# Cross attention on one core: where the weighing waits for the turned probabilities, and the place of the squares and sums of key units in the order of ScalarE and VectorE

### What does this kernel compute?

```python
q = (hidden_states @ Wq + bq).reshape(b, s, NH, HD)    # 16 heads of 128
k = (encoder_hidden_states @ Wk + bk).reshape(b, se, NKV, HD)   # 4 key heads, se = 1601
v = (encoder_hidden_states @ Wv + bv).reshape(b, se, NKV, HD)
q = _rmsnorm(q, qn_w)
k = _rmsnorm(k, kn_w)
scores = jnp.einsum('bhsd,bhed->bhse', q, k) * scale + attention_mask
probs = softmax(scores, axis=-1)
out = jnp.einsum('bhse,bhed->bhsd', probs, v)
return out.reshape(b, s, NH * HD) @ Wo
```

### What does the change do?

Two edits, both in `cross_stage`. On PE, `mix` waits for a group's low half at the part that first uses one of its tiles: for j = 2 at part 0 (tile 8), for j = 3 at part 3 (tile 12). On ACT `squares`, and on DVE `sum_squares`, move to an earlier place in the slot: ahead of the copies of turned probabilities, keys, values and queries. No instruction is added or left out, and all tables of slots stay as they are.

```diff
             def mix(i, m, x):
+                for j in range(DJ, SLOTS):
+                    if x == part_of[G * j]:
+                        pe.wait_ge(t_dve, d_count[t_index["probs", (i, 2 * m + 1, j)]])
                 if x == 0:
-                    pe.wait_ge(t_dve, d_count[t_index["probs", (i, 2 * m + 1, SLOTS - 1)]])
                     if pair(i, m) >= 2:
                         pe.wait_ge(of_ready, pair(i, m) - 1)
...
                 i, h = divmod(t - BND, PERIOD)
+                if t in raw_at:
+                    squares(raw_at[t])
                 if t in probs_at:
                     probs_hi(*probs_at[t])
...
-                if t in raw_at:
-                    squares(raw_at[t])
                 if t in exp_at:
                     exp(*exp_at[t])
...
                 if t in raw_at:
                     raw_rows(raw_at[t])
+                if t in sum_at:
+                    sum_squares(sum_at[t])
                 if t in probs_at:
                     probs_lo(*probs_at[t])
...
-                if t in sum_at:
-                    sum_squares(sum_at[t])
                 if t in weigh_at:
                     reciprocals(*weigh_at[t])
```

### Where does the old version spend its time?

How to read it: one execution, slowest core, us unless ns; L and a number is a source line. 1 busy time by engine, 2 the same in 40 slices (tenths; PEclk the granted TensorE clock), 3 DMA queues, 4 the chain that set the end, 5 groups by cost and what they waited for, 6 DMA issues and landing times. The chain is left out here.

```text
span 3279.2 us, 65100 instructions
## 1 busy us (share of the span) xinstructions
PE 2883.2 (88%) x21844; PEld 2019.7 (62%) x21844; DVE 2264.7 (69%) x6594; ACT 1812.3 (55%) x4159; POOL 1867.9 (57%) x1779
## 2 busy tenths in 40 slices
PE   7779989989989989989989989959589899978979
PEld 6636756756756756756756756736266666655666
DVE  4567767767767767767767767736688888875656
ACT  5446546546546546546546545534277677755544
POOL 0057667667667667667657756710356556547720
PEclk8899999999999999999999999979899999999979
DMA  1136626526526527627526526520344544435510
GB/s 42 34 106 123 108 47 129 107 48 129 104 48 130 104 45 133 104 46 134 100 46 134 101 45 116 96 56 30 104 74 82 85 85 82 82 80 197 169 63 27
DMA packets 794454, 293.14 MB, mean 89 GB/s; under 512 B 721024, under 2 KB 768648, under 8 KB 793868
## 3 DMA queue, kind: packets, MB, share of 16 engines
q1 hardware_dynamic: 794126, 288.98, 43.3%
HBM read 100.13 MB, written 12.58 MB: 34 GB/s over the span
## 5 line engine op out<-in xcount | busy, mean ns | idle before, releaser
L984 PE MATMUL ps<-cross_pT_sb,cross_v_sb 128*128 128x256 f16 (+1 forms) x4992 | 711.6, 273 | 52.7 <-DVE cross_pT_sb L1240 52.6
L1108 ACT ACTIVATE cross_sc_sb<-cross_sc_sb,cross_nmx_sb 128x1024 f32<-128x1024 f32 (+1 forms) x512 | 493.5, 964 | 204.3 <-DVE cross_nmx_sb L1265 202.0
L984 PEld LDWEIGHTS ps<-cross_pT_sb,cross_v_sb 128*128 128x128 f16 (+1 forms) x4992 | 471.6, 98 | 182.3 <-DVE cross_pT_sb L1240 66.5
L830 POOL TENSOR_TENSOR cross_stage_sb<-cross_sc_sb,cross_stage_sb 128x1024 f16<-128x1024 f32 x256 | 546.0, 2133 | 20.6
L828 POOL CAST cross_stage_sb<-cross_sc_sb 128x1024 f16<-128x1024 f32 x256 | 265.6, 1038 | 416.8 <-ACT cross_sc_sb L1108 415.6
L1260 DVE CUSTOM_DVE_ANT_0 cross_sc_sb<-ps,cross_mask_sb,cross_nm_sb 128x512 f32<-128x512 f32 (+1 forms) x768 | 452.1, 589 | 64.9 <-PE ps L948 63.8
L1240 DVE TENSOR_TENSOR cross_pT_sb<-ps,cross_pT_sb 128x512 f16<-128x512 f32 (+1 forms) x512 | 249.2, 487 | 160.7 <-ACT cross_pT_sb L1091 160.7
L948 PE MATMUL ps<-cross_kT_lo_sb,cross_qT_hi_sb 128*128 128x512 f16 (+1 forms) x1024 | 341.9, 334 | 0.0
L948 PE MATMUL ps<-cross_kT_hi_sb,cross_qT_hi_sb 128*128 128x512 f16 (+1 forms) x1024 | 340.3, 334 | 1.2 <-DVE cross_nm_sb L1260 1.2
L948 PE MATMUL ps<-cross_kT_hi_sb,cross_qT_lo_sb 128*128 128x512 f16 (+1 forms) x1024 | 340.8, 333 | 0.0
L1091 ACT CAST cross_pT_sb<-ps 128x512 f16<-128x512 f32 (+1 forms) x512 | 212.9, 416 | 165.4 <-PE ps L957 165.3
(11 more groups left out here) (417 smaller groups left out, 7359.8 us busy)
## 6 DMA issues: line engine op xcount, KB each, us to landing
cross_bq_sb<-x_bq SPq DMA_DIRECT2D x64, 256.0 KB, 3.6
memory_c_in_sb<-ctxT SPq DMA_DIRECT2D x8, 1601.0 KB, 6.8
cross_mask_sb<-mask SPq DMA_DIRECT2D x48, 256.0 KB, 3.0
memory_v_in_sb<-ctx SPq DMA_DIRECT2D x8, 1536.0 KB
cross_c_in_sb<-ctxT SPq DMA_DIRECT2D x21, 512.0 KB, 5.4
cross_pT_sb<-cross_stage_sb SPq DMA_TRANSPOSE x512, 3.2
rows<-gla_xo_sb SPq DMA_DIRECT2D x8, 256.0 KB, 2.1
cross_v_sb<-x_wq SPq DMA_DIRECT2D x4, 512.0 KB, 8.7
```

The source lines that it names most:

```text
L830: pool.tensor_tensor(lo, p, hi, ALU.subtract).then_inc(split_lo, 1)
L984: last = pe.matmul(ps[:, OB[m % 2], 0:2 * P], v[vv][0:rows[e], e, g * HD:(g + 1) * HD], pT(m % 2, pp, e)[0:rows[e]].rearrange("p g s -> p ...
L1108: act.activation(piece, piece, ACT.Exp, bias=nmx[:, n % 3:n % 3 + 1], scale=-1.0, accum_out=sums[:, n, part:part + 1]).then_inc(exp_done i ...
```

### How fast was the old version?

| | |
|---|---|
| median of 3 runs | 3273.78 us (3271.48 to 3277.26) |
| the profiled execution | 3280.93 us, span of its profile 3279.2 us |
| PE, DVE, ACT, POOL busy over the span | 88%, 69%, 55%, 57% |
| cross attention | about 160 to 2150 us of the span |
| granted clock of PE, mean | 0.96 of full speed |

### Did it help?

The kernel now needs 2.6% less time.

The changed kernel takes 3186.6 us (median of 4 runs, 3183.5 to 3199.1) where the kernel before took 3274.2 in the same set: 87.6 us less, ratio 0.9739 [0.9712, 0.9767]. The forecast was 97 us less and 3177. A second set of 5 runs, beside the experiments, gave 0.9746 [0.9723, 0.9768]. The profiled execution took 3188.3 us (span 3186.5).

The account below looks back on a forecast made before the run. PE was taken to bound the kernel, held in key stages by delays between engines. Terms of 60, 33 and 4 us made 97 less: 3184 from the profiled 3280.9, 3177 from the 3273.8 median; range 3149 to 3226 (8 in 10).

Parts of the forecast that it names:

- the likeliest case: Whole kernel: both edits pay roughly as worked out, 60 to 125 us less, 3149 to 3214; chance 0.68.
- Edit 1: Weighing in cross attention: its wait for DVE's low halves mostly goes, 66.5 - 6 = 60 us less.
- Edit 2, later key stages: Seven later key stages: earlier squares and sums cut PE's waits for POOL, 4.6 to 4.7 us each, 33 us less.
- 7 x (1.6 + 3.4): Later key stages: waits for POOL give back 1.5 to 1.6 us in the first half, 3.37 in the second.
- POOL's idle time ahead of key 8: Key stage: POOL's 3.54 us idle ahead of 700.28, waiting for the sum, would be gone.
- The two moves belong together: Key units: squares and sums must move together, since a unit's sum needs the squares one slot earlier; no separate size.
- First key stage: First key stage: after slot 6 POOL's idle times wait for the sum; 4 of 12.7 us saved, bounds 0 and 12.7.
- rival 6: All eight key stages: chain from bias add to next turn becomes serial, kernel slower, up to 3357; chance 0.04.
- Rival 2: Key stage: POOL's chain and rotating banks still hold PE, only the weighing's wait pays; 3214 to 3235; chance 0.12.
- Rival 3: Key stages: all PE's waits for POOL go; 3125 to 3149; chance 0.07.
- Rivals 4 and 5: Weighing's wait replaced by a later low half, above 3235, chance 0.06; waits only moved, within 7 us, chance 0.03.
- The port rival: Key stages: earlier sum on DVE stretches POOL operations by 1.09 us, 8.7 us a stage, 3247; no chance of its own.

Follow-up runs that it names:

- edit 2 alone: Changed kernel with the weighing's old wait, so only squares and sums moved; 3255.0 us, 0.9944 of the kernel before.
- the two POOL kernels: Epsilon add moved from POOL to DVE, first stage old 0.9710, sums alone forward 0.9659; last head's POOL split one slot later, sums alone forward, 0.9686.

### Why was the prediction right, and where it was not?

The side, the range (3149 to 3226) and the likeliest case (both edits pay) held. The measured terms are +7, -6 and -10 us against the forecast, and the last is a wrong sign. That the total is only 9 us off is in part luck, as the first miss offsets the second.

**Edit 1: forecast 60, measured 66.9.** The mechanism held to the letter: what is left is 5.6 us in 8 places with a longest of 1.5, where I had worked out some 6 us in eight. Seven pairs take 78.9 us instead of 82.5 (forecast 78 for 82), taken between starts of `divide`. The size was off by 7 us, and not by the count: eight sequences have 128 pair starts, and 114 of them waited. The other 14, the last pair of a sequence and the first of the next, seven times each, began 0.02 to 0.21 us behind the instruction before them, as here in the kernel before:

```profile
745.74 0.19 PE L948 MATMUL ps<-cross_kT_hi_sb,cross_qT_lo_sb 128*128 128x65 f16 x1
745.76 0.49 PE L984 MATMUL ps<-cross_pT_sb,cross_v_sb 128*128 128x256 f16 x3
```

Taken from the start of the instruction before it to the start of the weighing, all 128 starts together are 75.7 us before and 11.5 after, 64.2 less. That is 4 more than the forecast, because the weight load's idle time shows some 0.04 us too little of each wait, as 0.53 for 0.57 in the earlier trace rows. The other 3 us are clock: the rests between the key stages lost 4.8 us to stretches at low clock and lose 1.8 now (last section). 64.2 and 3.0 are the 67.2 us of the rests.

**Edit 2, later key stages: forecast 33, measured 26.7.** A stage at full clock gives 49.7 - 45.2 = 4.5 us (forecast 4.65). Over seven that is 31.5; 4.8 us of it did not arrive because more of the low-clock stretches fall into the key stages now (last section); edit 2 alone, with one such stretch, gives 350.1 - 317.6 = 32.5. Within a stage the parts were less well sized. The waits for POOL fell by 38 us in all, to 14.7, further than the 20 to 30 forecast; the forecast's own terms, 7 x (1.6 + 3.4), would have left 18. What comes back is 1.6 us a stage in the list of waits, not 1, so two misses cancel. The value product of slot 135 waits 0.41 us (forecast 0.5). The turn of slot 134 does not wait; the turn of slot 125 does, for the low half of key 0 (2.0 us in 7 places, 0.3 each). The value product of slot 130 was forecast at 0.25 and waits 0.93 us longer on average (13.2 - 6.7 us in 7 places). In the three stages at full clock that is 0.41 more (1.36). In the four with a low-clock stretch it is 1.2 to 1.4 more (2.2 to 2.3), and there PE has no wait for POOL at key 5, which is 0.91 in the three others. I took the delay of a copy as one bias add and one square at most, and overlooked that DVE's own bias add comes late in that slot. That POOL's idle time ahead of key 8 would be gone was also wrong: it is 3.12 us at 679.11 where it was 3.54. It no longer matters, as PE doesn't wait behind it.

**"The two moves belong together: the sum of a unit needs the squares one slot earlier."** This sentence of the prediction is the step that failed. The squares of a unit run at the end of their slot, and the sum at the front of the next slot needs nothing more. The sums alone forward give the whole gain and more: 3171.1 us, where both together have 3186.6 and 3190.7. The forecast's terms did not need the sentence, as they were worked out with both moves in place; what it cost is the better kernel, as I had no rival that split the edit in two.

**First key stage: forecast 4 less, measured 6.2 more.** I looked at POOL alone there. What counts is a loop of ACT and DVE, which the new place of the squares lengthens. The changed kernel:

```profile
204.38 0.68 DVE L1201 SCALAR_TENSOR_TENSOR cross_sc_sb<-ps,cross_bk_sb 128x512 f32<-128x512 f32 x1
...
205.09 0.63 ACT L1102 ACTIVATE cross_sq_sb<-cross_sc_sb 128x512 f32<-128x512 f32 x1 [2.98 <-DVE cross_sc_sb L1201]
205.63 0.57 ACT L1055 CAST cross_kT_hi_sb<-ps 128x512 f16<-128x512 f32 x1
...
206.10 1.06 ACT L1148 ACTIVATE cross_wq_hi_sb<-cross_v_sb 128x1024 f16<-128x1024 f32 x1
...
207.16 1.04 POOL L814 TENSOR_TENSOR cross_xo_sb<-cross_raw_sb,cross_rr_sb 128x512 f32<-128x512 f32 x1
207.19 2.10 DVE L1316 SCALAR_TENSOR_TENSOR cross_wq_lo_sb<-cross_v_sb,cross_wq_hi_sb 128x1024 f16<-128x1024 f32 x1 [0.26 <-ACT cross_wq_hi_sb L1148]
208.26 0.66 PE L924 MATMUL ps<-ident,cross_xo_sb 128*128 128x128 f32 x4 [3.08 <-POOL cross_xo_sb L814]
...
209.21 0.68 DVE L1201 SCALAR_TENSOR_TENSOR cross_sc_sb<-ps,cross_bk_sb 128x512 f32<-128x512 f32 x1
```

and with the sums alone forward:

```profile
205.44 0.68 DVE L1201 SCALAR_TENSOR_TENSOR cross_sc_sb<-ps,cross_bk_sb 128x512 f32<-128x512 f32 x1
...
206.69 1.04 ACT L1148 ACTIVATE cross_wq_hi_sb<-cross_v_sb 128x1024 f16<-128x1024 f32 x1
...
207.76 1.22 DVE L1316 SCALAR_TENSOR_TENSOR cross_wq_lo_sb<-cross_v_sb,cross_wq_hi_sb 128x1024 f16<-128x1024 f32 x1 [0.45 <-ACT cross_wq_hi_sb L1148]
...
208.90 0.68 DVE L1201 SCALAR_TENSOR_TENSOR cross_sc_sb<-ps,cross_bk_sb 128x512 f32<-128x512 f32 x1
```

With the sums alone forward, the way from one bias add to the next (bias add, squares, split of weights on ACT, split on DVE, next bias add) takes 3.46 us. In the changed kernel the copy of the turned key stands inside this loop too (205.63 to 206.10, 0.47 us), and DVE's split lasts 2.10 instead of 1.22 behind a multiply of POOL that began 0.03 us earlier (as do the splits of 187.91 and 212.01). Together this is 1.35, and the loop takes 4.83. The loop is not as long in every slot: from the first bias add to the 13th the changed kernel takes 48.05 us (172.45 to 220.50), the kernel before 40.53 (179.36 to 219.89). With the sums at their old place the whole stage is 57.4 us with the squares in their own slot and 50.3 with them one slot later, so here too it is ACT's wait at the squares that costs. This is rival 6's serial chain, which I had priced for all eight stages, given 4 in 100, and then looked for in rows of a later stage only.

**The rivals.** Rival 2 (only edit 1 pays) falls with edit 2 alone at 0.9944. Rival 3 falls with the time, and POOL's chain still binds at keys 3 to 5, as the two POOL kernels show. Rivals 4 and 5 fall with line 986's 5.6 us. Rival 6 falls as a whole with the time, though its chain is what the squares cost. The port rival falls as well: in the changed kernel POOL's multiply takes 1.04 us at 669.38 while DVE sums at 669.96.

### What carries over to other kernels?

On an engine that works in order, put an instruction where its input is already there when its turn comes; in this kernel, moving it ahead of work that is ready cost what it waited, not what it worked. When an edit moves a producer and its consumer together, price each alone: here one half was worth 40 us and the other cost 20. And price a wait from start to start: the idle time that the profile lists was a few hundredths of a us short in each of 114 places.

### What did the runs show of the hardware?

**POOL and DVE block each other at the splits of weights.** With the sums alone forward, in the first key stage:

```profile
203.22 2.29 DVE L1316 SCALAR_TENSOR_TENSOR cross_wo_lo_sb<-cross_stage_sb,cross_wo_hi_sb 128x2048 f16<-128x2048 f32 x1 [1.30 <-ACT cross_wo_hi_sb L1148]
...
203.38 3.03 POOL L814 TENSOR_TENSOR cross_nrm_sb<-cross_sc_sb,cross_rr_sb 128x512 f32<-128x512 f32 x1
```

The multiply, 1.04 us elsewhere, ends 0.90 us after DVE's end at 205.51. In the changed kernel it is the other way round: the multiply of 207.16 starts 0.03 us ahead of DVE's split and takes its 1.04, and the split takes 2.10 instead of 1.22. In these two pairs the one that starts first keeps its time. The Trainium skill, SBUF — State Buffer, "SBUF: two separate sides", calls the pair of ports that the two share an exclusive lock, held for the whole instruction by the one that starts first, for a VectorE operation with two SBUF inputs too; these rows agree (1.04 to 3.03, 1.22 to 2.10). Two pairs of the kernel before do not fit as well: the POOL operation of 186.74 in the earlier trace rows starts 0.01 us ahead of DVE's split and is itself the one that is stretched, and where POOL's operation on 4 columns starts at 209.88 (1.04 us), DVE's split of 209.93 keeps its 1.22.

**The low clock follows some of the short idle times, so it moves with the waits.** The changed kernel around the turn of key 3:

```profile
655.00:660.00 5.00, 4.93 (x33) 3.04 (x31) 3.84 (x8) 3.11 (x6) 4.67 (x6) 1.00 0.28 54
660.00:662.16 2.16, 0.29 (x1) 0.13 (x1) 1.91 (x4) 0.78 (x2) 2.03 (x2) 1.00 0.63 121
662.16:664.00 1.84, 1.84 (x11) 1.48 (x12) 0.68 (x2) 0.59 (x1) 1.65 (x3) 0.67 0.00 0
664.00:668.00 4.00, 4.00 (x19) 2.04 (x17) 1.46 (x3) 0.69 (x2) 3.63 (x6) 0.73 0.02 4
```

After a wait of 1.73 us the granted clock is 0.67 and 0.73, a mixture of its two levels, 1.2 and 2.4 GHz, though PE is busy throughout. This costs 1.35 us (a stage at full clock lasts 45.22, this one 46.57). Not every wait is followed by it: behind the one of 2.32 us at 674.85 the clock stayed at 1.00 (674.85 to 678). In the seven later key stages all such stretches together are 323.4 - 7 x 45.2 = 7.0 us, and were 2.2 before; in the seven rests between them they are 1.8 us and were 4.8. The first key stage has a lower clock too, 0.88 against 1.00 in the kernel before. How its 6.2 us divide between the longer loop and the clock stays open; with the squares alone forward the stage is as long, 57.4 us, at 0.97.
